# Last attention of a four-layer network: TensorE, ScalarE, VectorE and GpSimd orders of the tile pipeline rearranged

**Trace summary.** One profiled execution on the slowest core, in us unless ns is written; L12 is line 12 of the kernel. 1 busy time (PEld: TensorE's weight loads), 2 busy tenths in 40 slices (PEclk: granted clock), 3 DMA queues, 4 the chain that ended last, 5 costly groups with the idle time before them and its releaser, 6 DMA issues. The chain is left out here.

```text
span 2683.4 us, 42792 instructions
## 1 busy us (share of the span) xinstructions
PE 2303.4 (86%) x16277; PEld 1253.7 (47%) x16456; DVE 1895.1 (71%) x3049; ACT 1295.8 (48%) x2510; POOL 1120.2 (42%) x917
## 2 busy tenths in 40 slices
PE   2899999999999999679768974538888988799999
PEld 1565555555655555345444542113444444234444
DVE  6577767777677766567557768927888885787665
ACT  3344444444444444245424433336676775456665
POOL 1233232423243312123243433754655554466666
PEclk9999999999999999799879987558999999899999
DMA  4110101010101000100010000010000000220000
GB/s 165 40 41 1 40 2 40 1 41 2 41 1 40 20 14 1 66 24 25 1 58 5 5 0 24 0 56 17 24 17 17 25 9 1 72 71 17 16 17 16
DMA packets 25569, 72.01 MB, mean 27 GB/s; under 512 B 3154, under 2 KB 11986, under 8 KB 23052
## 3 DMA queue, kind: packets, MB, share of 16 engines
q1 hardware_dynamic: 25356, 69.14, 7.3%
HBM read 63.89 MB, written 4.19 MB: 25 GB/s over the span
## 5 line engine op out<-in xcount | busy, mean ns | idle before, releaser
L524 PE MATMUL a_ring<-a_w,a_ot 128*128 128x512 bf16 x1504 | 336.9, 381 | 2.0 <-issue 0.3
L450 PE MATMUL a_ring<-x_high,a_w 128*128 128x512 bf16 x961 | 296.6, 380 | 1.6
L3058 PE MATMUL f_ring<-f_xt,f_wgu 128*128 128x512 bf16 x877 | 230.0, 381 | 2.9 <-DVE f_part L3221 0.6
L3221 DVE SCALAR_TENSOR_TENSOR f_part<-f_ring,f_s_cols,f_part 128x512 f32<-128x512 f32 x224 | 167.9, 750 | 89.7 <-ACT f_part L3131 86.2
L392 POOL TENSOR_TENSOR a_q_r<-a_q_se,a_minus_half 128x16 f32<-128x16 f32 x32 | 92.8, 2901 | 327.5 <-DVE a_q_se L706 327.5
L524 PEld LDWEIGHTS a_ring<-a_w,a_ot 128*128 128x128 bf16 x1536 | 145.9, 98 | 174.8 <-issue 9.4
L3131 ACT ACTIVATE f_part<-f_ring,f_s_cols 128x512 f32<-128x512 f32 x224 | 153.3, 686 | 118.3 <-PE f_ring L3058 118.3
L2995 POOL TENSOR_TENSOR f_part<-f_part 128x512 f32<-128x512 f32 x112 | 159.5, 1424 | 118.2 <-DVE f_part L3221 118.2
L450 PE MATMUL a_ring<-x_low,a_w 128*128 128x512 bf16 x512 | 194.3, 380 | 1.8 <-issue 0.2
L434 PE MATMUL a_ring<-a_w,ctx_high 128*128 128x256 bf16 x1024 | 171.6, 275 | 25.0 <-DVE a_w L743 21.7
L581 ACT ACTIVATE a_sc<-a_sc 128x1024 f32<-128x1024 f32 x32 | 33.8, 1058 | 314.5 <-DVE a_sc L651 314.5
(11 more groups left out here) (377 smaller groups left out, 5538.4 us busy)
## 6 DMA issues: line engine op xcount, KB each, us to landing
staged<-in_w SPq DMA_DIRECT2D x8, 2560.0 KB, 23.0
staged<-in_f_w SPq DMA_DIRECT2D x14, 768.0 KB, 4.0
x_res<-in_x SPq DMA_DIRECT2D x4, 1024.0 KB, 10.1
ctx_f<-in_ctxT SPq DMA_DIRECT2D x4, 1024.0 KB, 14.7
e_c_f<-in_ctx SPq DMA_DIRECT2D x8, 512.0 KB, 3.3
a_rows_f<-in_ctx SPq DMA_DIRECT2D x16, 256.0 KB, 3.2
a_ct<-in_ctxT SPq DMA_DIRECT2D x16, 256.0 KB, 2.7
out_x<-x_res SPq DMA_DIRECT2D x16, 256.0 KB, 2.0
```

The lines of the kernel that those rows point to most:

```text
L450: last = nc.tensor.matmul(out[:], wg[a][:, cols:cols + HD0], env.xt[b][:, c, (k % NS) * W:(k % NS + 1) * W], start=(c == 0 and i == 0), st ...
L524: last = nc.tensor.matmul(out[:], ot[a][:, h, t * P:(t + 1) * P], wg[b][:, WO0 + h * D:WO0 + (h + 1) * D], start=(h == 0 and i == 0), stop ...
L3058: last = nc.tensor.matmul(bank(key)[:], wgu[:, c, i, k * P:(k + 1) * P], xt[p][:, n % 2, k, :], start=(p == 0), stop=(p == 1))
L3221: nc.vector.scalar_tensor_tensor(acc, bank(key)[:], s_cols[:, s % C3, i, k:k + 1], acc, ALU.mult, ALU.add).then_inc(dve_out, 1)
```

**Starting point.**

| what | value |
|---|---|
| median of 3 runs | 2685.19 us (2684.49 to 2685.2) |
| profiled execution, its own time | 2685.12 us |
| span of its instructions | 2683.4 us |
| TensorE matmuls busy | 2303.4 us (86%) |
| VectorE busy | 1895.1 us (71%) |
| ScalarE busy | 1295.8 us (48%) |
| GpSimd busy | 1120.2 us (42%) |

**Reference program.**

```python
def _L3_xattn_ref(q, k, v, Wq, Wk, Wv, Wo, bo, g):
    DIM, HEADS, DIM_HEAD = 64, 8, 64
    SCALE = DIM_HEAD ** (-0.5)
    b = q.shape[0]                                   # 32, q/k/v: (32, 64, 512)
    qh = jnp.einsum('bcn,oc->bon', q, Wq).reshape(b, HEADS, DIM_HEAD, -1)
    kh = jnp.einsum('bcn,oc->bon', k, Wk).reshape(b, HEADS, DIM_HEAD, -1)
    vh = jnp.einsum('bcn,oc->bon', v, Wv).reshape(b, HEADS, DIM_HEAD, -1)
    qh = jax.nn.softmax(qh, axis=-2) * SCALE
    kh = jax.nn.softmax(kh, axis=-1)
    context = jnp.einsum('bhdn,bhen->bhde', kh, vh)
    out = jnp.einsum('bhde,bhdn->bhen', context, qh).reshape(b, HEADS * DIM_HEAD, -1)
    out = jnp.einsum('bcn,oc->bon', out, Wo) + bo[None, :, None]
    norm = jnp.maximum(jnp.sqrt(jnp.sum(out * out, axis=1, keepdims=True)), 1e-12)
    return out / norm * g * np.sqrt(DIM)
# x = x + tanh(g_xattn[3]) * _L3_xattn_ref(layernorm(x), ctx, ctx, ...)
```

**Modification.** On each engine the order of the quarters is changed; the operations are the same. The list `order`, which gives the places in the ring, is changed to match TensorE's new order.

```diff
--- before.py
+++ after.py
@@ -2399,8 +2399,8 @@
         order = []
         for T in range(NT + 3):
             tile = {"key": T - 1, "query": T - 2, "squares": T - 3, "mixers": T - 2, "repeat": T - 3}
-            for name, m in (("key", 0), ("key", 1), ("squares", 0), ("mixers", 0), ("key", 2), ("query", 0), ("key", 3),
-                            ("query", 1), ("repeat", 0), ("query", 2), ("query", 3)):
+            for name, m in (("key", 0), ("key", 1), ("key", 2), ("mixers", 0), ("squares", 0), ("query", 0), ("key", 3),
+                            ("query", 1), ("query", 2), ("query", 3), ("repeat", 0)):
                 if 0 <= tile[name] < NT:
                     order += [(name, tile[name], m, r) for r in range(2 if name in ("key", "query") else 1)]
         at = {key: i for i, key in enumerate(order)}
@@ -2501,22 +2501,23 @@
             for T in range(NT + 3):
                 if 2 <= T < NT + 2:
                     query_probs(T - 2, 3)
+                if T >= 4:
+                    add(T - 4)
                 if T < NT:
                     norm(T)
-                if T >= 3:
-                    out_norm(T - 3)
                 if 1 <= T <= NT:
                     query_probs(T - 1, 0)
                 if T + 1 < NT:
                     split_context(T + 1)
                 if 1 <= T <= NT:
                     query_probs(T - 1, 1)
+                if T >= 3:
+                    out_norm(T - 3)
                 if T < NT:
                     split_rows(T)
-                if T >= 3:
-                    add(T - 3)
                 if 1 <= T <= NT:
                     query_probs(T - 1, 2)
+            add(NT - 1)
 
         @block.tensor
         def _(pe):
@@ -2634,50 +2635,50 @@
                     turn_keys(T - 1, 0)
                 if A:
                     keys(T, 0)
+                if E:
+                    output(T - 3, 2)
                 if Bq:
                     turn_keys(T - 1, 1)
+                    context(T - 1, 0)
                     queries(T - 1, 0)
-                    context(T - 1, 0)
                 if E:
-                    squares(T - 3)
+                    output(T - 3, 3)
+                if Bq:
+                    turn_keys(T - 1, 2)
+                if A:
+                    keys(T, 1)
                 if Bq:
                     context(T - 1, 1)
                 if C:
                     mixers(T - 2)
                 if Bq:
-                    turn_keys(T - 1, 2)
-                if A:
-                    keys(T, 1)
+                    queries(T - 1, 1)
+                if E:
+                    squares(T - 3)
                 if C:
                     turn_queries(T - 2, 0)
                 if Bq:
-                    queries(T - 1, 1)
                     context(T - 1, 2)
-                if C:
-                    output(T - 2, 0)
-                if Bq:
                     turn_keys(T - 1, 3)
                 if A:
                     keys(T, 2)
                 if C:
+                    output(T - 2, 0)
                     turn_queries(T - 2, 1)
                 if Bq:
                     queries(T - 1, 2)
                     context(T - 1, 3)
-                if E:
-                    repeat(T - 3)
                 if C:
-                    output(T - 2, 1)
                     turn_queries(T - 2, 2)
                 if A:
                     keys(T, 3)
                 if C:
+                    output(T - 2, 1)
                     turn_queries(T - 2, 3)
                 if Bq:
                     queries(T - 1, 3)
-                if C:
-                    output(T - 2, 2)
-                    output(T - 2, 3)
+                if E:
+                    repeat(T - 3)
 
         @block.scalar
         def _(act):
@@ -2728,35 +2729,35 @@
                     queries(T - 2, 3)
                 if Bq:
                     keys_out(T - 1, 0)
+                if A:
+                    keys(T, 0)
+                if Bq:
                     keys_out(T - 1, 1)
                 if E:
                     output(T - 3)
+                if Bq:
+                    keys_out(T - 1, 2)
+                    queries(T - 1, 0)
                 if A:
-                    keys(T, 0)
-                if Bq:
-                    queries(T - 1, 0)
-                    keys_out(T - 1, 2)
+                    keys(T, 1)
                 if C:
                     queries_out(T - 2, 0)
+                if Bq:
+                    keys_out(T - 1, 3)
+                    queries(T - 1, 1)
                 if A:
-                    keys(T, 1)
-                if Bq:
-                    queries(T - 1, 1)
-                    keys_out(T - 1, 3)
+                    keys(T, 2)
                 if C:
                     queries_out(T - 2, 1)
-                if A:
-                    keys(T, 2)
                 if Bq:
                     queries(T - 1, 2)
+                    context_out(T - 1)
                 if C:
                     queries_out(T - 2, 2)
-                if Bq:
-                    context_out(T - 1)
+                if A:
+                    keys(T, 3)
                 if C:
                     queries_out(T - 2, 3)
-                if A:
-                    keys(T, 3)
 
         @block.vector
         def _(dve):
@@ -2849,29 +2850,29 @@
                 if Bq:
                     queries(T - 1, 0)
                     key_sums(T - 1)
-                if E:
-                    squares(T - 3)
-                if C:
-                    mixers(T - 2)
                 if A:
                     moments(T)
                     keys(T, 1)
+                if C:
+                    mixers(T - 2)
                 if Bq:
                     sums(T - 1, 0)
                     queries(T - 1, 1)
+                if E:
+                    squares(T - 3)
                 if A:
                     normalized(T)
                     keys(T, 2)
                 if Bq:
                     sums(T - 1, 1)
                     queries(T - 1, 2)
-                if E:
-                    scaled(T - 3)
                 if A:
                     keys(T, 3)
                 if Bq:
                     sums(T - 1, 2)
                     queries(T - 1, 3)
+                if E:
+                    scaled(T - 3)
```

**After the run.** New time over old: 1.0217, so slower.

| | before | changed |
|---|---|---|
| median | 2685.19 us (2684.49 to 2685.85) | 2743.39 us (2742.64 to 2745.06) |
| span of the profiled execution | 2683.4 us | 2740.9 us |
| TensorE matmuls busy | 2303.4 us | 2334.6 us |
| VectorE busy | 1895.1 us | 1892.8 us |
| mean granted clock of TensorE, profiled execution | 0.94 | 0.926 |

The changed kernel is slower by 58 us: ratio of the mean times 1.0217, 95% interval 1.0203 to 1.0231. The instructions are the same in number, yet TensorE is busy for 31 us longer.

The account below looks back on a forecast made before the run. TensorE, the busiest engine, was taken to set the pace. Minus 1.6 us for earlier evictions plus 2.7 us for a new wait gave 1.1 us a tile over 14 steps, 16 us: 2701 us, range 2684 to 2716.

Parts of the forecast that it names:

- The sum: Whole attention step on TensorE: minus 1.6 plus 2.7 gives 1.1 us a tile over 14 steps, 16 us slower.
- The new wait for the squares' bank: Second half of query quarter 0's transpose on TensorE waits for VectorE's read of the squares, 2.7 us with latencies.
- The price of that wait: TensorE at the squares' bank: the wait adds 2.7 us a tile; no slower clock was included.
- The gain of 1.6 us a step from the earlier evictions: TensorE's waits before two transpose groups, 2.8 us a tile: 1.6 us goes, 1.2 us stays.
- The later repeat lies off the path: The repeat, moved later in the step, was claimed to lie off the path; no time was added for it.
- The rival, that VectorE might come to the squares 2 us sooner: VectorE's waits before query quarter 0 shrink; a tile loses 1 us, about 2671 us; chance of faster 0.12.

**Why the direction was right and the size was wrong.**

The main cause of the 58 us (2685.19 to 2743.39 us) is the place of VectorE's 0.16 us read of the squares. It frees one of the two banks of the ring, and the change put it behind the maximum and subtraction of query quarter 1, while TensorE needed the bank for the next transpose. With that read alone moved ahead of the two operations the kernel took 2686.09 us against 2743.39, ratio to the kernel before 1.0001 (0.9991 to 1.0010). The loss of a step has two parts, and three periods give them: 28.10 us with the read moved, 30.48 us with the read late but ten matmuls by zeros put into TensorE's wait, 32.42 us as changed. So 2.4 us are the wait itself and 1.9 us the clock that falls in it; the 13 steps in which all stages run make 56 us.

Point by point, 2701 us had been predicted, 16 us slower, with a range of 2684 to 2716. The sum was 1.1 us a step over 14 steps; there are 13 such steps, and 1.1 times 14 is 15.4, which was written as 16. Both are small beside what follows:

- **The new wait for the squares' bank, taken as 2.7 us a step: right.** The working was that VectorE reaches the read 10.3 us after TensorE began query quarter 0, while TensorE needs the bank after about 7.9 us (their difference is 2.4; 2.5 was written). The trace has 10.0 us (1967.54 to 1977.58) and 7.5 us (to 1975.01), and the wait measured 2.62 us, 13 times. So this could be seen from the order of the ring and VectorE's row of work, before any run.
- **The price of that wait: the first step that failed.** The sum counted the wait at its own length and all TensorE work behind it at full speed. In the wait the granted clock fell from 1.00 to 0.50, and a context quarter took 1.98 us instead of 1.08, in every other step a key transpose 1.97 instead of 1.09. With ten matmuls by zeros put into the wait, which left the bank as late as before, the clock stayed at 1.00 and the kernel took 2717.87 us, 25.5 us less. In the steady part of the kernel before, waits of 1.22 and 1.23 us had left the clock at 1.00, and so gave no hint of this price. Its longer waits, in its first tiles and in one of its last, are shown below this list; one of them did. In the Trainium skill, "TensorE: Matmul & The Clock Gate", section "HAM oscillation — how this bites in real kernels", tells of a kernel whose recurring wait in each tile lets the clock gate close, so that each tile's matmuls begin at half rate; this trace agrees, with 0.50 in every step. There the wait is one for a DMA, of some 3 to 5 us; here one of 2.62 us was enough.
- **The gain of 1.6 us a step from the earlier evictions, with 1.2 us of waits left: the second step that failed.** Of the 20.0 us of waits in 200 us that it started from, 17.2 were for turned keys and 2.8 for VectorE's mixers. The waits for turned keys did go (from 17.5 and 17.2 us in 400 us to 2.6). But other waits of nearly the same sum took their place: 1.17 us for the scaling of the repeat, 0.85 and 0.50 us for query evictions, 2.5 us a step where 1.2 had been left. All three stand in front of a place of the two-bank ring. With squares and repeat both put back, the later contexts and outputs and the earlier evictions remained, and the kernel took 2681.82 us against 2685.35 for the kernel before: the whole intended gain is 3.5 us, 0.3 us a step.
- **"The later repeat lies off the path": wrong, by a little.** Put at the end of the step, it holds a bank that the next step's first key transpose needs, until VectorE has done query quarter 3. With the repeat alone put in its old place the kernel took 2738.33 us, 5 us less than as changed; with the squares in their old place too, this gave 6 us (2688.15 to 2681.82 us).
- **The rival, that VectorE might come to the squares 2 us sooner because its waits in front of query quarter 0 shrink: did not occur.** That wait of VectorE grew, from 0.49 to 1.16 us. From query quarter 0 to the read VectorE had no idle time, as the prediction had taken it, and TensorE's wait was the same in each step.

The kernel before, in the first tiles of this attention and in one of the last, has two longer waits of TensorE, with either outcome:

```profile
1838.07 1.97 PE L2572 MATMUL a_ring<-ident,a_kexp 128*128 128x128 f32 x8 [2.09 <-ACT a_kexp L2691]
...
2233.64 1.15 PE L2572 MATMUL a_ring<-ident,a_kexp 128*128 128x128 f32 x8 [1.98 <-ACT a_kt L2708]
```

```profile
1838.00:1840.00 2.00, 1.93 (x10) 1.60 (x12) 1.97 (x2) 0.01 (x1) 1.71 (x1) 0.50 0.00 0
```

Behind the first, 2.09 us long and not the only wait in its 10 us, the clock was at 0.50 and a key transpose took 1.97 us. In and behind the second, 1.98 us long, the clock was 1.00 (in each 2 us from 2232 to 2236). So a fall of the clock could have stood in the prediction as a risk with a price, though not as a certainty.

In numbers of a step: the waits of TensorE rose by 2.3 us (2.8 to 5.1) where 1.1 had been predicted, and the clock added 1.9 to 2.0 us where nothing had been predicted. Together they give the measured 4.3.

What stays open: the later addition of the residual and the order of the contexts and outputs were not run by themselves; they were only seen together, in the kernel with squares and repeat put back, to cost nothing. The steps of the changed kernel take 31.9 and 32.9 us in turn because the clock is low for about 3.5 and about 7 us in turn; with the wait filled they are even, 30.48 us. What decides between the two, and why a wait of 1.98 us in the kernel before left the clock at 1.00 and one of 2.09 us did not, no run here shows.

**What to carry to other kernels.**

When the places of a buffer ring are reordered, look for each place at its reader's queue: the bank comes free at the reader's place in its engine's order, not when the data is there, and a read of 0.16 us may stand behind 2.4 us of unrelated work. Put such short reads ahead of long operations that nobody waits for. Price a new recurring wait of TensorE with the granted clock in mind: here one cost 2.4 us itself and another 1.9 us in slow matmuls behind it; a test that fills the wait with matmuls by zeros tells the two apart. Before any run, look for waits of that length anywhere in the trace at hand, its first and last tiles too, and read the granted clock behind them in stretches of 2 us.

**What the runs showed of the hardware.**

A single wait of 2.62 us in a step of 32 us took the granted clock to 0.50 in each of the 13 steps, for about 3.5 or about 7 us, while the same gap with 1.27 us of matmuls by zeros in front and 1.41 us idle left it at 1.00. So ten added matmuls a step made the kernel 25.5 us faster. The line of clock digits on the page showed 9 for the steady part both before and after the change; only stretches of 50 us or less showed the fall.

VectorE did not take the read of the squares ahead of its turn: the read waited for no data (they had been written 2.9 us earlier), only for its turn. In the Trainium skill, "TensorE: Matmul & The Clock Gate", section "Architectural detail: the array is 16× 32×32, not 1× 128×128", says that VectorE's queue is strictly first in, first out; the trace agrees, with the read at 1977.42 directly behind the subtraction from 1976.28.
